# Attention preparation in another order, latents read straight from PSUM, late weights awaited inside the attention, first low key parts on GpSimd

## The chip, the cores and the metric

One Trainium2 chip, all 8 of its cores. Each core runs the same program on its own run of tokens (four cores to each of the two sequences), with no exchange between cores. The metric is the device time of the slowest core, in microseconds (us). Before the change it is 482.57 us (median of 3 runs, 481.48 to 482.61).

## The reference

The input is x of shape (2, 1024, 128). A layer norm is followed by an attention with 16 heads, added to x; then another layer norm and a two-layer local-attention stack, added as well. Cut to the attention:

```python
nq = _rms(x @ w_cq, g_qnorm)                  # 96 wide
q = concat([nq @ w_dq_nope, _rope(nq @ w_dq_rope)])          # 32 + 64 a head
ckv = _rms(x @ w_ckv, g_kvnorm)               # 32 wide
k1 = concat([ckv @ w_dk_nope, _rope(x @ w_krope) / N_HEAD])  # latent keys
kw = concat([..., _rope(x @ w_wink)]);  vw = x @ w_winv      # full keys, values
sel = the 32 tokens with the highest x @ w_imp; ks, vs from sel
out = g0*attn(q, k1, v1) + g1*attn(q, ks, vs) + g2*attn(q, kw, vw)
out @ w_proj
```

The three gates g come from a softmax over the mean of x @ w_gate. The stack that follows works on windows of 64 tokens and is not touched by the change.

## The kernel before

The program of a core has three blocks, one behind the other; a block begins on all engines when every engine has finished the block before it.

**The preparation** (function prepare, profile lines 76 to 374). The 1024 keys of a core lie in KT = 8 tiles of 128 tokens, its queries in the last QT = 3 tiles. `x` has 16 tiles, loaded in four chunks of four: chunks 0 and 1 are the core's own 1024 slots, chunks 2 and 3 the whole sequence, from which `yn` is made, used for the token choice and the gates. VectorE makes mean and variance (L162 to L167) and the normalised `y` (L173), TensorE transposes it into `yT` (L326). From `yT` TensorE makes the latents (L342, in PSUM banks 2 to 5) and the values V, one tile at a time (L352, banks 0 and 7 by turns). VectorE copies the latents to `z` and `zq` (L193, L196), rotates (L210 to L213) and normalises them (L215, L216), TensorE transposes `zk` and `zqn` (L360, L365). SyncE's queue issues all weight loads (L148 to L154), the last of them `wproj`, `wp`, `iota`, `cs2`, `wselk` and `wselv`, which only steps in the middle of the attention read; SyncE then waits for all of them before the block ends. GpSimd clears the padding rows of buffer 0 of `qp` and `kp` (L243, L245), then makes the low parts `wkl` (L250), `yTl` (L254) and the normalised `cN` (L256).

**The attention** (function latent_attention) follows ORDER, a list written by hand, over 8 pairs of heads; each engine walks the same list and takes its own part of every step. Operands are split into high and low parts, HI and LO. For four heads at a time the steps kA, kB, kt, kC rotate the keys in `ks`; `kh` (ScalarE, L751) makes the high parts, `kl` (VectorE, L903) the low parts, `kCl` (L907) those of the part without rotation. `ql` and `qBl` do it for the queries. SyncE's queue then copies them by DMA into the operand buffers of one pair: `qp` (L536, L539: 8 DMAs) and `kp` (L549: 6 DMAs). For the first group the queue's order is qp.0, kp.0, kp.1, qp.1, mt.0. kp.0 starts behind `k_hi`, `k_lo`, `k2_hi` and `kCl`:

```python
sp.wait_ge(S("k_hi"), 2 * g + 2)
sp.wait_ge(S("k_lo"), 2 * g + 2)
sp.wait_ge(S("k2_hi"), g + 1)
wait_read(sp, "kC", g)
```

The steps `mx` find the largest score of each row, `mt` (SyncE L557) puts it into `qp`, and the first step `S` (scores, TensorE L622 to L624) waits for that. ScalarE makes the exponentials (L770), GpSimd sums them (L847, L850). At its start SyncE clears the semaphores of the preparation and copies two rows into `kp` (L512); GpSimd clears the padding rows of buffer 1 of `kp` and `qp` (L820, L822).

**The later layers** follow, with a list of their own.

Of the kernel before, what the change touches and what calls it, by code (L numbers as in the profile page):

```python
# [18 lines left out]
F32 = mybir.dt.float32  # L19
# [4 lines left out]
P = 128  # L24
B, T, C = 2, 1024, 128
NCORES = 8
KT = T // P
QT = 3
# [47 lines left out]
def prepare(nc, ins, K, late, ps, S):  # L76
    NT = 2 * KT
    CH = 4
    EARLY = 6
    with ExitStack() as ctx:  # L80
        def sb(name, shape, dt=F32):
# [20 lines left out]
        z = sb("z", [P, KT, LAT])  # L102
        zq = sb("zq", [P, QT, QL])
# [17 lines left out]
        small = [(wlat[:], ins["w_lat"]), (cosn[:], ins["cos_keys"]), (cols[:], ins["cols"]), (kx1[QK:, :], ins["key_rows"]),  # L121
# [5 lines left out]
            (K["res"][:], ins["x_own"].rearrange("(t p) c -> p t c", p=P)),  # L127
            (late["wproj4"][:], w_proj.rearrange("(g p) c -> p g c", p=P)),
# [28 lines left out]
        @block.vector  # L157
        def _(dve):
# [10 lines left out]
            def normalise(c):  # L169
                dve.wait_ge(S("ln_rstd"), c + 1)  # L170
                for t in range(CH * c, CH * (c + 1)):
                    dst = y[:, t, :] if t < KT else late["yn"][:, t - KT, :]
                    dve.tensor_scalar(dst, x[:, t, :], mv[:, t, 0:1], rstd[:, t:t + 1], ALU.subtract, ALU.mult).then_inc(S("y_ready"), 1)  # L173


# [7 lines left out]
            for c in range(2, 4):  # L183
                statistics(c)
# [6 lines left out]
            for g in range(KT // 2):  # L191
                dve.wait_ge(S("lat_full"), g + 1)
                dve.tensor_copy(z[:, 2 * g:2 * g + 2, :], ps[:, 2 + g, :].rearrange("p (e n) -> p e n", e=2)[:, :, QL:QL + LAT]).then_inc(S("lat_copied"), 1)  # L193
            for j in range(QT):
                t = KT - QT + j
                dve.tensor_copy(zq[:, j, :], ps[:, 2 + t // 2, BANK // 2 * (t % 2):BANK // 2 * (t % 2) + QL]).then_inc(S("latq_copied"), 1)  # L196

            dve.wait_ge(S("squares"), 1)
            dve.tensor_reduce(ssq[:, 0:KT], sqk[:], AX.X, ALU.add).then_inc(S("ssq"), 1)
            dve.wait_ge(S("squares"), 2)  # L200
# [4 lines left out]

            x1, x2 = z[:, :, KVL:KVL + HALF], z[:, :, KVL + HALF:LAT]
# [8 lines left out]
            dve.tensor_tensor(zk[:, :, ROPE:], z[:, :, 0:KVL], rrms[:, 0:KT].unsqueeze(2).to_broadcast([P, KT, KVL]), ALU.mult).then_inc(S("zk"), 1)  # L215
            dve.tensor_tensor(zqn[:], zq[:], rrms[:, KT:].unsqueeze(2).to_broadcast([P, QT, QL]), ALU.mult).then_inc(S("zq"), 1)  # L216

            dve.wait_ge(S("weightsT"), 1)
            dve.wait_ge(S("diag_zero"), 2)
            for n, dst in enumerate((wdk_diag, late["diag"])):  # L220
                if n:
                    normalise(2)
                for r in range(4):
                    rows = slice(32 * r, 32 * r + 32)
                    dve.tensor_copy(dst[rows, :, rows], ps[rows, 6, P * n:P * (n + 1)].rearrange("p (g d) -> p g d", g=QUADS)).then_inc(S("diag"), 1)
            normalise(3)
# [5 lines left out]
            dve.wait_ge(S("v_full"), KT)  # L232
# [1424 lines left out]
```

## Time and profile before

| what | value |
|---|---|
| median of 3 runs | 482.57 us |
| the profiled execution's own time | 482.39 us |
| span of its slowest core (core 1) | 480.6 us |
| spans of the other cores | 473.2 to 479.0 us |
| TensorE busy | 405.2 us, 84% |
| VectorE busy | 335.7 us, 70% |
| ScalarE busy | 219.3 us, 46% |
| GpSimd busy | 251.6 us, 52% |

The span runs from the first to the last instruction of a core. The time of the execution is 1.8 us more than the longest span. Busy shares are means over stages that differ: the start of the program is served by loads, the attention by TensorE and GpSimd, the last layers by VectorE. All rows are of core 1 unless the group says otherwise.

### The profile page before, as it was taken

To read this page: it belongs to the slowest core of one execution; us is meant where nothing else is said; L and a number is where in the kernel's file an instruction comes from. 1 tells how busy PE (TensorE), PEld (TensorE's weight loads), DVE (VectorE), ACT (ScalarE), POOL (GpSimd) and SP (SyncE) were. 2 spreads that over 40 slices of the span, in tenths; PEclk is the share of its full clock that TensorE was granted. 3 is DMA by queue.
4 is the path that set the end of the run, shared out by engine and by line. 5 is a ranking of instruction groups with operands and counts; after the bars stand their busy time and mean duration, and the time that the engine had idled before them with its cause. 6 is when DMAs were issued, how large, how long until landed. Compare 5 with 4: busy or idle time off the path is not lost. (4 is left out here: it accounts for less than half of the span.)

```text
span 480.6 us, 7779 instructions; the slowest of 8 cores (473.2 to 480.6 us)
## 1 busy us (share of the span) xinstructions
PE 405.2 (84%) x2541; PEld 289.6 (60%) x2541; DVE 335.7 (70%) x797; ACT 219.3 (46%) x463; POOL 251.6 (52%) x223
## 2 busy tenths in 40 slices
PE   1758596969995999999999989998998677887795
PEld 1536274747765767767667767676775334764485
DVE  7585989796869669855858957447002499769974
ACT  2552401341262325454333553353543378877964
POOL 7326000594336817849917959867897645114110
PEclk9997999997997999999999999999999789999999
DMA  7690694000055171046270064090471020001100
GB/s 200 133 204 5 142 208 109 1 0 2 2 120 110 31 159 41 1 99 133 56 162 16 2 131 101 15 206 12 97 232 24 1 57 0 1 2 33 25 0 18
DMA packets 23480, 34.76 MB, mean 72 GB/s; under 512 B 9820, under 2 KB 16486, under 8 KB 21776
## 3 DMA queue, kind: packets, MB, share of 16 engines
q1 hardware_dynamic: 22240, 33.67, 32.3%
q10 hardware_dynamic: 1200, 0.59, 0.5%
q8 instruction: 21, 0.34, 0.3%
q14 instruction: 19, 0.16, 0.1%
HBM read 10.64 MB, written 0.20 MB: 23 GB/s over the span
## 5 line engine op out<-in xcount | busy, mean ns | idle before, releaser
L850 POOL TENSOR_TENSOR psum<-psum,prs 128x712 f32<-128x712 f32 (+2 forms) x96 | 148.4, 1561 | 17.9 <-ACT prs L770 13.8
L770 ACT ACTIVATE prs<-ps 128x712 f32<-128x712 f32 (+2 forms) x128 | 89.1, 697 | 135.7 <-PE ps L624 121.6
L918 DVE TENSOR_REDUCE whole<-ps 128x1 f32<-128x768 f32 (+2 forms) x84 | 80.2, 955 | 34.5 <-PE ps L603 33.3
L847 POOL TENSOR_TENSOR psum<-prs 128x712 f32<-128x712 f32 x16 | 27.7, 1749 | 97.8 <-ACT prs L770 49.6
L622 PE MATMUL ps<-qp,kH 128*128 128x356 f32 (+1 forms) x128 | 46.9, 367 | 7.0 <-issue 2.8
L640 PE MATMUL ps<-prs,cN 128*32 128x356 f32 (+2 forms) x256 | 45.9, 443 | 1.8 <-POOL prs L836 1.7
L640 PE MATMUL ps<-prs,V 128*32 128x356 f32 (+2 forms) x256 | 45.9, 443 | 0.0
L623 PE MATMUL ps<-qp,kp 128*128 128x356 f32 (+1 forms) x128 | 41.1, 321 | 0.0
L624 PE MATMUL ps<-qp,kH 128*128 128x356 f32 (+1 forms) x128 | 41.1, 321 | 0.0
L622 PE MATMUL ps<-qp,kp 128*128 128x356 f32 (+1 forms) x128 | 41.1, 321 | 0.0
L623 PE MATMUL ps<-qp,kL 128*128 128x356 f32 (+1 forms) x128 | 41.1, 321 | 0.0
L624 PE MATMUL ps<-qp,kp 128*128 128x356 f32 (+1 forms) x128 | 41.0, 321 | 0.0
L622 PEld LDWEIGHTS ps<-qp,kH 128*128 128x128 f32 x128 | 24.6, 193 | 25.6 <-issue 11.7
L602 PE MATMUL ps<-kH,qp 96*128 96x512 f32 (+2 forms) x48 | 21.2, 443 | 9.6 <-DVE last L920 5.2
L836 POOL TENSOR_SCALAR_AFFINE_SELECT prs<-prs 128x256 f32<-128x256 f32 (+1 forms) x48 | 21.6, 449 | 13.8 <-ACT prs L770 13.6
L1365 POOL TENSOR_TENSOR f_turned<-f_turned,f_sines 128x512 f32<-128x512 f32 x12 | 15.5, 1299 | 23.1 <-DVE f_sines L1412 23.1
L932 DVE TENSOR_TENSOR tO<-ps,tO 128x356 f32<-128x356 f32 x8 | 4.2, 525 | 33.3 <-ACT tO L778 27.6
L623 PEld LDWEIGHTS ps<-qp,kL 128*128 128x128 f32 x128 | 24.9, 195 | 1.1 <-issue 0.3
L624 PEld LDWEIGHTS ps<-qp,kH 128*128 128x128 f32 x128 | 24.8, 194 | 0.0
L623 PEld LDWEIGHTS ps<-qp,kp 128*128 128x128 f32 x128 | 24.8, 194 | 0.0
L622 PEld LDWEIGHTS ps<-qp,kp 128*128 128x128 f32 x128 | 24.8, 194 | 0.0
L624 PEld LDWEIGHTS ps<-qp,kp 128*128 128x128 f32 x128 | 24.8, 193 | 0.0
(276 smaller groups left out, 942.1 us busy)
## 6 DMA issues: line engine op xcount, KB each, us to landing
kp<-ks SPq DMA_DIRECT2D x48, 256.0 KB, 5.0
qp<-qs SPq DMA_DIRECT2D x32, 192.0 KB, 3.1
qp<-qs SPq DMA_DIRECT2D x32, 96.0 KB, 3.0
wqkv<-in_w_qkv SPq DMA_DIRECT2D x1, 1536.0 KB
f_vO<-f_vN SPq DMA_DIRECT2D x10, 128.0 KB, 2.3
cs<-in_cos_slots SPq DMA_DIRECT2D x4, 256.0 KB, 6.4
wk<-in_w_wink SPq DMA_DIRECT2D x1, 768.0 KB, 9.8
wselk<-in_w_selk SPq DMA_DIRECT2D x1, 768.0 KB, 9.7
```

The source lines that it names most:

```text
L602: pe.matmul(A[:, 0, BANK - w:BANK], q, keys[:, 0:w], start=True, stop=True)
L622: pe.matmul(o, kh, ql, start=True, stop=False)
L623: pe.matmul(o, kl, qh, start=False, stop=False)
L624: mm = pe.matmul(o, kh, qh, start=False, stop=True)
L640: mm = pe.matmul(ps[row:row + 32, OUT, lo:NQ], lhsT, prs[:, nth(u, i, e) % NPR, a, lo:], start=(i == 0), stop=(i == KT - 1))
L770: act.activation(prs[:, n % NPR, :, lo:], pair(k)[:, :, lo:NQ], ACT.Exp).then_inc(free[k], 1)
L836: pool.affine_select(out=d, in_=d, pattern=[[0, 2], [1, at + P - lo]], compare_op=ALU.is_ge, fill=0.0, base=lo - at, channel_multiplier=-1 ...
L847: pool.tensor_tensor(psum[b][:, e, :, lo:], prs[:, nth(u, 0, e) % NPR, :, lo:], tile[:, :, lo:], ALU.add).then_inc(S(f"summed{e}"), 1)
L850: pool.tensor_tensor(psum[b][:, e, :, lo:], psum[b][:, e, :, lo:], tile[:, :, lo:], ALU.add).then_inc(S(f"summed{e}"), 1)
L918: dve.tensor_reduce(whole[:, n:n + 1], scores[:, 0:2 * w - P], AX.X, ALU.max).then_inc(S("open_keys"), 1)
L932: dve.tensor_tensor(tO[u % 2][:, SKIP:], ps[:, OUT, SKIP:NQ], tO[u % 2][:, SKIP:], ALU.mult).then_inc(S("out_read"), 1)
L1365: pool.tensor_tensor(turned[i][t][:], turned[i][t][:], sines[i][t][:], ALU.add).then_inc(S(f"turned_{op[1]}"), 1)
```

## The change

Loads: the two later chunks of x go from ScalarE's queue to SyncE's, behind the small weights; `wlat` gets a semaphore of its own; six tensors (seven DMAs) get one that belongs to the attention, so the end of the preparation no longer waits for them, and each step that reads them waits instead. Latents: `z` and `zq` are gone, squares, rotation and normalisation read PSUM. Values: even tiles are evicted by ScalarE, odd ones by VectorE, and all but two are made behind the absorbed weights. `cN` goes to VectorE, `yn` to GpSimd. The padding rows of both buffers of `kp` and `qp` are cleared in the attention. Step `kl` of the first four heads goes from VectorE to GpSimd.

```diff
-def prepare(nc, ins, K, late, ps, S):
+def prepare(nc, ins, K, late, ps, S, A):
-    EARLY = 6
+    EARLY = 2
-        z = sb("z", [P, KT, LAT])
-        zq = sb("zq", [P, QT, QL])
-        small = [(wlat[:], ins["w_lat"]), (cosn[:], ins["cos_keys"]), ...
+        small = [(cosn[:], ins["cos_keys"]), ...
             (K["res"][:], ins["x_own"].rearrange("(t p) c -> p t c", p=P)),
+        ]
+        later_weights = [
             (late["wproj4"][:], w_proj.rearrange("(g p) c -> p g c", p=P)),
 ...
@@ sync engine of the preparation
+            sp.dma_start(wlat[:], ins["w_lat"]).then_inc(S("wlat_loaded"), 16)
             for dst, src in small:
                 sp.dma_start(dst, src).then_inc(S("small_loaded"), 16)
+            for c in range(2, 4):
+                sp.dma_start(x[:, chunk(c), :], x_v[:, chunk(c), :]).then_inc(S(f"x_loaded{c}"), 16)
             for dst, src in first:
                 sp.dma_start(dst, src).then_inc(S("first_loaded"), 16)
             for dst, src in weights:
                 sp.dma_start(dst, src).then_inc(S("weights_loaded"), 16)
+            for dst, src in later_weights:
+                sp.dma_start(dst, src).then_inc(A("late_weights"), 16)
             sp.wait_ge(S("weights_loaded"), WEIGHTS)
+
+        def latents(lo, hi, part=slice(2, 6)):
+            return ps[:, part, :].rearrange("p k (e n) -> p (k e) n", e=2)[:, :, lo:hi]
@@ vector engine of the preparation
+            def diagonal(n, dst):
+                dve.wait_ge(S("weightsT"), 1)
+                dve.wait_ge(S("diag_zero"), 2)
+                for r in range(4):
+                    ...
+            def values_out(t):
+                dve.wait_ge(S("odd_values"), t // 2 + 1)
+                dve.tensor_copy(V[:, t, :], ps[:, 7, :]).then_inc(S("odd_kept"), 1)
-            for c in range(2, 4):
-                statistics(c)
-            for g in range(KT // 2):
-                dve.wait_ge(S("lat_full"), g + 1)
-                dve.tensor_copy(z[:, 2 * g:2 * g + 2, :], ps[:, 2 + g, :]...).then_inc(S("lat_copied"), 1)
-            for j in range(QT):
-                ...
-                dve.tensor_copy(zq[:, j, :], ps[...]).then_inc(S("latq_copied"), 1)
-            x1, x2 = z[:, :, KVL:KVL + HALF], z[:, :, KVL + HALF:LAT]
+            x1, x2 = latents(QL + KVL, QL + KVL + HALF), latents(QL + KVL + HALF, QL + LAT)
-            dve.tensor_tensor(zk[:, :, ROPE:], z[:, :, 0:KVL], rrms[...]...
-            dve.tensor_tensor(zqn[:], zq[:], rrms[...]...
-            (four copies of wdk_diag, normalise(2), four copies of diag, normalise(3))
+            dve.tensor_tensor(zk[:, :, ROPE:], latents(QL, QL + KVL), rrms[...]...
+            dve.tensor_tensor(zqn[:], latents(0, QL)[:, KT - QT:, :], rrms[...]...
+            dve.tensor_tensor(K["cN"][:], latents(QL, QL + KVL), rrms[...]...
+            diagonal(0, wdk_diag)
+            values_out(1)
+            diagonal(1, late["diag"])
+            values_out(3)
+            for c in range(2, 4):
+                statistics(c)
+            values_out(5)
             (two differences kL1)
-            dve.wait_ge(S("v_full"), KT)
-            dve.tensor_copy(V[:, KT - 1, :], ps[:, 7, :]).then_inc(S("last_values"), 1)
+            values_out(7)
@@ GpSimd of the preparation
-            for n, tile in enumerate((K["qp"][0], K["kp"][0])):
-                pool.memset(tile[QK:].bitcast(F32), 0.0).then_inc(S("rows_cleared"), 1)
-                pool.wait_ge(S("rows_cleared"), n + 1)
-            pool.memset(K["qp"][0][QK:QK + 2]..., 1.0).then_inc(S("query_rows"), 1)
-            pool.tensor_tensor(K["cN"][:], z[:, :, 0:KVL], rrms[...]...
+            for c in range(2, 4):
+                pool.wait_ge(S("ln_rstd"), c + 1)
+                for t in range(CH * c, CH * (c + 1)):
+                    pool.tensor_scalar(late["yn"][:, t - KT, :], x[:, t, :], mv[:, t, 0:1], rstd[:, t:t + 1], ALU.subtract, ALU.mult).then_inc(S("yn_ready"), 1)
@@ scalar engine of the preparation (order before, order after)
-  x2, x3 loads, roots 0 1, yT 0 1, roots 2 3, wqnT, wkh x3, squares of z and zq, V0, rrms, yTh 0 1, V1 to V5,
-  kx1/kH1 of both halves, nqT, wq, V6
+  roots 0 1, yT 0 1, yTh 0 1, squares from PSUM, wqnT, rrms, wkh x3, V0, kx1/kH1 of both halves, V2, nqT, wq,
+  roots 2 3, V4, V6
@@ tensor engine of the preparation (order before, order after)
-  y transposes, weight transposes, latents, values 0 to 5, zk and zqn transposes, absorbed weights, values 6 7
+  y transposes, latents, weight transposes, zk and zqn transposes (behind zk, zq and cN), values 0 1,
+  absorbed weights, values 2 to 7 (each from 2 on behind the eviction of the same bank two before)
@@ attention, sync engine
-            key_rows(0)
-            sp.wait_ge(S("rows_cleared"), 2)
-            key_rows(1)
+            for b in range(2):
+                sp.wait_ge(S("rows_cleared"), b + 1)
+                key_rows(b)
@@ attention, tensor engine: at wvo, selv, selk, selw; vector engine: at wps, rank, selr
+                            pe.wait_ge(S("late_weights"), LATE_WEIGHTS)
@@ attention, GpSimd
-            for tile in (kp[1], qp[1]):
+            for n, tile in enumerate(kp + qp):
                 pool.memset(tile[QK:].bitcast(F32), 0.0).then_inc(S("rows_cleared"), 1)
-                pool.wait_ge(S("rows_cleared"), 1 if tile is kp[1] else 2)
-            pool.memset(qp[1][QK:QK + 2, :, :, HI, :]..., 1.0).then_inc(S("rows_set"), 1)
+                pool.wait_ge(S("rows_cleared"), n + 1)
+            for n, tile in enumerate(qp):
+                pool.memset(tile[QK:QK + 2, :, :, HI, :]..., 1.0).then_inc(S("rows_set"), 1)
+                pool.wait_ge(S("rows_set"), n + 1)
             for step in STEPS:
                 op, u = step[0], step[1]
-                if op == "S":
+                if op == "kl" and u == 0:
+                    for n, s in enumerate((X2, X1)):
+                        pool.wait_ge(S("k_hi"), n + 1)
+                        pool.tensor_tensor(KS[s][:, LO, :], KS[s][:, LO, :].bitcast(F32), KS[s][:, HI, :].bitcast(F32), ALU.subtract).then_inc(S("k_lo"), 1)
+                elif op == "S":
@@ attention, vector engine
-                elif op == "kl":
+                elif op == "kl" and u:
```

## Rows read from the trace of the kernel before

**Rows 1.** Cores: span from first to last instruction, mean granted TensorE clock.

```profile
core 3: 479.0 us, clock 0.957
```

**Rows 2.** Waits of SyncE's queue: us in total, times, longest us.

```profile
SPq L80 <- DMA wselv<-in_w_selv: 9.5, 1, 9.5
```

**Rows 3.** DMA issues of 0 to 45 us: count, KB, median us to landing.

```profile
res<-in_x_own SPq DMA_DIRECT2D x1, 192.0 KB, 8.5
```

**Rows 4.** Timeline, end of preparation, start of attention: start us, us, what, idle before.

```profile
22.00 0.43 SPq L154 DMA_DIRECT2D res<-in_x_own  x1
...
34.12 0.69 DVE L233 COPY V<-ps 128x512 f32<-128x512 f32 x1
36.90 3.51 POOL L820 MEMSET kp<- 32x4096 f32 x1 [9.72 <-POOLq L80]
...
40.46 2.65 POOL L820 MEMSET qp<- 32x3072 f32 x1
```

**Rows 5.** Timeline of core 3: the same end, the start, and its kp copies.

```profile
32.87 0.69 DVE L233 COPY V<-ps 128x512 f32<-128x512 f32 x1
33.89 0.88 PE L571 MATMUL ps<-res,ident 128*128 128x384 f32 x2 [2.93 <-PEq L80]
...
52.49 14.11 SPq L549 DMA_DIRECT2D kp<-ks  x12
```

**Rows 6.** Timeline, SyncE's queue from qp.0 on, and the first score matmul.

```profile
50.40 1.38 SPq L536 DMA_DIRECT2D qp<-qs  x2
...
56.38 14.00 SPq L549 DMA_DIRECT2D kp<-ks  x12
...
77.48 55.52 SPq L557 DMA_DIRECT2D qp<-mT  x8
...
81.42 0.40 PE L622 MATMUL ps<-qp,kH 128*128 128x356 f32 x1 [2.77 <-issue]
```

**Rows 7.** Timeline, VectorE on the first queries and keys.

```profile
48.49 0.95 DVE L877 TENSOR_TENSOR qs<-qs 128x768 fp32r<-128x768 f32 x1
...
52.56 2.36 DVE L903 TENSOR_TENSOR ks<-ks 128x1024 fp32r<-128x1024 f32 x2
...
54.84 1.22 DVE L907 TENSOR_TENSOR ks<-ps,ks 128x1024 fp32r<-128x1024 f32 x1
```

**Rows 8.** Groups of instructions, GpSimd: busy us, mean ns of one, idle before.

```profile
L250 POOL TENSOR_TENSOR wkl<-wk,wkh 128x512 fp32r<-128x512 f32 x3 | 3.7, 1268 | 8.4 <-ACT wkh L290 8.4
```

**Rows 9.** Timeline of the preparation: what its chain is made of.

```profile
7.29 0.91 DVE L162 BATCH_NORM_STATS2 stats<-x 128x6 f32<-128x128 f32 x4
...
8.22 1.37 POOL L245 MEMSET qp<- 2x1536 f32 x1
...
8.67 0.96 DVE L167 TENSOR_SCALAR var<-mv 128x4 f32<-128x4 f32 x1
...
11.86 0.60 ACT L283 ACTIVATE yT<-ps 128x512 f32<-128x512 f32 x1 [0.30 <-PE ps L326]
...
12.38 0.17 DVE L167 TENSOR_SCALAR var<-mv 128x4 f32<-128x4 f32 x1
...
14.51 0.15 DVE L186 TENSOR_SCALAR gqs<-cols 96x1 f32<-96x1 f32 x1 [0.71 <-DMA wdv<-in_w_dv]
...
16.22 4.31 PE L342 MATMUL ps<-wlat,yT 128*128 128x96 f32 x16
...
22.57 0.42 DVE L210 TENSOR_TENSOR ra<-z,cosn 128x256 f32<-128x256 f32 x1
...
23.75 2.67 POOL L254 TENSOR_TENSOR yTl<-yT,yTh 128x512 fp32r<-128x512 f32 x2 [2.01 <-ACT yTh L300]
23.82 1.48 DVE L210 TENSOR_TENSOR ra<-z,cosn 128x256 f32<-128x256 f32 x1
...
29.38 1.11 PE L371 MATMUL ps<-wdk_diag,wqnT 128*96 128x128 f32 x8
...
30.33 1.88 PE L352 MATMUL ps<-wwinv,yT 128*128 128x512 f32 x4
```

More of the change, by code:

```diff
@@ L214, in _ @@
             dve.wait_ge(S("rrms"), 1)
[L215 to L226, printed above, removed]
+            dve.tensor_tensor(zk[:, :, ROPE:], latents(QL, QL + KVL), rrms[:, 0:KT].unsqueeze(2).to_broadcast([P, KT, KVL]), ALU.mult).then_inc(S("zk"), 1)
+            dve.tensor_tensor(zqn[:], latents(0, QL)[:, KT - QT:, :], rrms[:, KT:].unsqueeze(2).to_broadcast([P, QT, QL]), ALU.mult).then_inc(S("zq"), 1)
+            dve.tensor_tensor(K["cN"][:], latents(QL, QL + KVL), rrms[:, 0:KT].unsqueeze(2).to_broadcast([P, KT, KVL]), ALU.mult).then_inc(S("cN"), 1)
+            diagonal(0, wdk_diag)
[5 more added lines that the diff above has]
+            values_out(5)
             for c in range(2):
@@ L260, in _ @@
             act.dma_start(ident[:], ins["ident"]).then_inc(S("ident_loaded"), 16)
-            for c in range(2, 4):
-                act.dma_start(x[:, chunk(c), :], x_v[:, chunk(c), :]).then_inc(S(f"x_loaded{c}"), 16)
             act.preload_act_table_set("natural_log_exp_and_others")
@@ L316, in _ @@
             act.activation(wq[0:QL, :, 3, :], ps[0:QL, 2, :].rearrange("l (g n) -> l g n", n=P), ACT.Copy).then_inc(S("wq"), 1)
-            for t in range(EARLY, KT - 1):
+            for c in range(2, 4):
+                root_of_variance(c)
+            for t in range(4, KT, 2):
                 values_out(t)
@@ L328, in _ @@
                     mm.then_inc(S("yT_full"), 1)
+            pe.wait_ge(S("wlat_loaded"), 16)
+            for t in range(KT):
+                if t % CH == 0:
+                    pe.wait_ge(S("yT"), t // CH + 1)
+                lo, at = 0 if t >= KT - QT else QL, BANK // 2 * (t % 2)
+                mm = pe.matmul(ps[:, 2 + t // 2, at + lo:at + QL + LAT], yT[:, P * t:P * (t + 1)], wlat[:, lo:QL + LAT], start=True, stop=True)
+                if t % 2:
+                    mm.then_inc(S("lat_full"), 1)
             pe.wait_ge(S("small_loaded"), SMALL)
@@ L336, in _ @@
             mm.then_inc(S("weightsT"), 1)
-            for t in range(KT):
-                if t % CH == 0:
-                    pe.wait_ge(S("yT"), t // CH + 1)
-                lo, at = 0 if t >= KT - QT else QL, BANK // 2 * (t % 2)
-                mm = pe.matmul(ps[:, 2 + t // 2, at + lo:at + QL + LAT], yT[:, P * t:P * (t + 1)], wlat[:, lo:QL + LAT], start=True, stop=True)
-                if t % 2:
-                    mm.then_inc(S("lat_full"), 1)
             def values(t):
@@ L348, in values @@
                     pe.wait_ge(S("first_loaded"), 16 * len(first))
+                if t == 1:
                     pe.wait_ge(S("wqnT"), 1)
                 if t >= 2:
-                    pe.wait_ge(S("v"), t - 1)
-                pe.matmul(ps[:, 7 * (t % 2), :], yT[:, P * t:P * (t + 1)], wwinv[:], start=True, stop=True).then_inc(S("v_full"), 1)
-            for t in range(EARLY):
-                values(t)
+                    pe.wait_ge(S("odd_kept" if t % 2 else "even_kept"), t // 2)
+                pe.matmul(ps[:, 7 * (t % 2), :], yT[:, P * t:P * (t + 1)], wwinv[:], start=True, stop=True).then_inc(S("odd_values" if t % 2 else "even_values"), 1)
             pe.wait_ge(S("zk"), 1)
-            pe.wait_ge(S("latq_copied"), QT)
+            pe.wait_ge(S("zq"), 1)
+            pe.wait_ge(S("cN"), 1)
             for t in range(KT):
@@ L366, in _ @@
             mm.then_inc(S("nq_full"), 1)
+            for t in range(EARLY):
+                values(t)
             pe.wait_ge(S("diag"), 4)
```

67 lines of the change are left out of this document (32 added, 35 removed).

## The prediction

> **What bounds the kernel now.** I read the spans of the cores, the waits of SyncE's queue, the timeline of the first 100 us engine by engine, and the same stretch on core 3. The profiled execution took 482.39 us; its longest span is core 1's 480.6, so 1.8 us lie around the span, and it stands 0.2 under the median of 482.57. Core 3 is next with 479.0 [rows 1].
>
> Core 1's preparation ends in a wait of 9.5 us for the load of wselv [rows 2], which no step needs before the middle of the attention. VectorE's last preparation work ends at 34.12 + 0.69 = 34.81, the attention starts at T0 = 36.90 [rows 4]. So the late loads cost core 1 about 1.8 us, no more. On core 3 VectorE ends at 33.56 and the attention starts at 33.89 [rows 5]: there the engines are the bound, and a block starts 0.33 us behind them.
>
> From then on the reader is to watch SyncE's queue. It begins qp.0 at 50.40, kp.0 and kp.1 at 56.38, the row maxima at 77.48, and the first score matmul follows at 81.42 [rows 6]. It issues copies without a gap: what moves the start of kp.0 moves the first score by the same amount, 25.04 us later, and the attention behind it. kp.0 starts 19.48 us after T0 on core 1 and 52.49 - 33.89 = 18.60 us after it on core 3 [rows 4 to 6]. So the change has two terms: where T0 goes, and where kp.0 goes relative to T0.
>
> **Term 1, T0.** Removed from before the chain: GpSimd's memsets of qp and kp. While the one of 8.22 to 9.59 ran, a VectorE step of 4 elements took 0.96 us; alone it takes 0.17 [rows 9]. The two x chunks that competed with the first ones come later, too. The second chunk's statistics began at 7.29; they can't begin before the first chunk is through, at about 5.65. I take 5.65 and keep 7.3 as the other end. Then, in order:
> - statistics to variance 1.38 (7.29 to 8.67) and 0.17: 7.2;
> - normalise, transpose, evict: 9.63 (end of the blocked step) to 12.46 (end of L283) is 2.83: 10.0 [rows 9];
> - latents 4.31, of which the first half overlaps the eviction of the second: 13.5. This group was at 16.22 to 20.53, so 7 us are won here, and the copies to z are gone;
> - squares twice about 0.43: 14.4. VectorE stands before them in its own queue at the small weights, which came at 14.5, and has three small steps: 15.0;
> - four reductions and scalings 1.1, rotation 6 x 0.42, three normalisations 3 x 0.42: 19.8. The last of them is cN, which is added to VectorE; zk, zqn and cN read PSUM.
>
> Here the added waits take back what was won. TensorE had six of eight value products done by this point and now has none: 11 transposes 1.6, values 0 and 1 (0.94 each by 1.88 for two), absorbed weights 1.11, values 2 and 3: 26.3 [rows 9]. VectorE evicts value 3 (0.69): 27.0, and only then takes the statistics of the two later chunks, 2 x 1.4: 29.8. ScalarE's roots of them (0.4) stand ahead of its eviction of value 4 (0.6): 30.8. That eviction holds value 6, and 7 is behind it: 1.9, then 0.69: 33.4. With 0.33 to the start, T0 = 33.7 on core 1 and, its chain being a tenth or two shorter, 33.6 on core 3. Hidden beside this: wkl and yTl on GpSimd (done by 25) and its eight new steps for yn. Those are behind the roots; the trace has no such step. From below they cost nothing, from above a two-input step of 512 elements, 1.27 [rows 8], each, which would end near 40; a quarter of the elements is nearest to a quarter of it, and with a fixed part I take 0.45: done by 32, hidden. The remaining weights end with res, landed at 22.00 + 8.5 = 30.5 [rows 3, 4]; SyncE issues two more loads before it, 1 us at most, still hidden by 1.9.
>
> Term 1 is -3.2 on core 1 and -0.3 on core 3. Its ends: everything early by 1.7 (statistics sooner, small weights sooner), T0 = 32.0; second chunk as late as before, T0 = 35.3.
>
> **Term 2, kp.0 after T0.** GpSimd now clears four tiles and sets two: 2 x 3.51 + 2 x 2.65 [rows 4] + 2 x 1.37 [rows 9], with five gaps of 0.05: 15.3 us. Behind that in its queue stand the two subtractions of kl.0, 128x1024 each. 128x512 takes 1.268 [rows 8], so 2 x 2.54 = 5.1. Their inputs are there (VectorE could start its own at 52.56 - 36.90 = 15.66 after T0 [rows 7]; core 3 earlier), so k_lo is complete at 20.4 and kp.0 starts at 20.5. From below, if the subtractions took what VectorE's 2.36 for both took, 17.7, and kp.0 would stay where it is, behind qp.0; from above, with each held once by a VectorE step, 22.6.
>
> VectorE is freed of 2.36 us and gains nothing: its next step kCl waits for ScalarE's k2_hi and starts at 54.84 [rows 7] in both cases, that is 17.9 after T0. qp.0's copies end at 56.2, 19.3 after T0, so SyncE waits a new 1.2 us. Term 2 is +1.0 on core 1 (20.5 against 19.5) and +1.9 on core 3 (against 18.6).
>
> The Trainium skill, page "SBUF — State Buffer", section "SBUF: two separate sides", says that VectorE and GpSimd share a port pair as an exclusive lock, but that a VectorE step with two SBUF inputs is held only against a GpSimd step that reads SBUF. By that rule the memsets would not hold ql.0 and kt.0, and Term 2 stays as summed. The trace shows the lock (0.96 against 0.17 beside a memset; 1.48 against 0.42 beside yTl) but no two-input step beside a memset.
>
> The other edits are free: the waits for late_weights stand 9 us and more after T0, when the loads, issued as before, have landed (by 36.90 on core 1); the cleared rows of kp arrive 3.5 and 7.1 us after T0, SyncE needs them before qp.0, 12 us after it.
>
> **Sum.** Core 1: 480.6 - 3.2 + 1.0 = 478.4. Core 3: 479.0 - 0.3 + 1.9 = 480.6. The slowest core is then where it was; some of core 3's length may be chance of this execution, so I take 0.2 off the 482.4 that this gives: 482.2 us.
>
> **Rivals.**
> - *Faster: the preparation ends earlier than my sum.* T0 = 32.0 on all cores: core 3 gets -1.9 + 1.9 and stays at 479.0, core 1 goes to 476.7; 480.8 us. For it: seven us are really won up to the latents. Against it: the tail from 19.8 on is a chain of waits, most of them added. A variant is that kl.0 doesn't bind (GpSimd quicker than rows 8 say): core 3 at 478.7, 480.5 us. Together 0.30.
> - *Slower: memsets hold two-input steps.* ql.0 starts 11.6 us after T0 [rows 4, 7], at least 10.3 with TensorE quick, and GpSimd clears qp from 9.8 to 12.5. If VectorE is held, ql.0 ends at 13.4, qBl and half of kt.0 at 15.4, the other half meets the last memset and ends at 17.4; kl.0 then runs 17.4 to 22.5, kp.0 at 22.6, 2.1 us later than forecast: core 3 at 482.7, 484.5 us. For it: a step of one input was held so. It decides wherever ql.0 comes before 12.5. Chance 0.15.
> - *Slower: T0 is 35.3* (the second chunk as late as ever, or yn long on GpSimd): core 3 +1.4 + 1.9, 482.3, 484.1 us. Chance 0.10.
> - Forecast: 0.45.
>
> A measurement of this kernel can tell about 0.3% (1.45 us) from no change. The first rivals lie beyond that on the fast side, the two slow ones beyond it on the other: faster 0.30, same 0.45, slower 0.25. The range leaves out the far parts of both: 479.4 to 484.7.
>
> **What would show it.** T0 near 33.7 on all cores, with TensorE's values 6 and 7 and an eviction by VectorE last; latents done by 14; SyncE waiting for GpSimd before kp.0, 20.5 us after T0; L877 at 0.95 us beside a memset (1.5 or more means the slow rival). The forecast is wrong if kp.0 starts less than 19 us after T0, or if the first score does not lie 25 us behind it.

## The result: 485.01 us, 0.57% slower

| | before | after |
|---|---|---|
| median of 14 runs each | 482.28 us | 485.01 us (482.7 to 488.5) |
| ratio | | 1.0057, 95% interval 1.0035 to 1.0079 |
| profiled execution | 482.39 us | 485.95 us |
| its longest span | core 1, 480.6 us | core 4, 484.2 us |

The ratio leaves out the executions in which the cores of one die were slowed as a whole (488.5 us is one of them). The time lies 0.3 us above the range of the forecast, on its slow side. The cores of the profiled execution after, from first to last instruction, with the mean granted clock of TensorE:

```profile
core 1: 480.6 us, clock 0.957
core 2: 479.5 us, clock 0.904
...
core 4: 484.2 us, clock 0.947
...
core 6: 471.9 us, clock 0.964
```

Core 1 is as long as before. Cores 2 and 3 had a granted clock of 0.81 for 137 us between 28 and 188; they come up again under "What the body does". To see where the others went, I read five marks on each core of both executions and took the mean over the eight. "Body" is from the first score to the start of the later layers.

| mean of 8 cores, us | before | after | difference |
|---|---|---|---|
| T0, start of the attention | 34.78 | 36.17 | +1.39 |
| kp.0 behind T0 | 18.91 | 20.16 | +1.25 |
| first score behind kp.0 | 25.10 | 24.82 | -0.28 |
| first score | 78.79 | 81.15 | +2.36 |
| body of the attention | 291.84 | 292.01 | +0.17 |

So the loss is there before the first score, and both of its parts are losses. **T0**, in the timeline of core 1 after (start, duration, engine, line, operation, idle before it and its releaser), which answers to [rows 4]:

```profile
9.86 3.22 PE L329 MATMUL ps<-wlat,yT 128*128 128x96 f32 x16
...
28.37 6.92 POOL L253 TENSOR_SCALAR yn<-x,mv,rstd 128x128 f32<-128x128 f32 x8 [3.82 <-ACT rstd L264]
...
32.23 0.69 DVE L191 COPY V<-ps 128x512 f32<-128x512 f32 x1 [1.39 <-PE ps L348]
...
35.61 7.08 POOL L823 MEMSET kp<- 32x4096 f32 x2 [0.31 <-POOLq L80]
35.65 1.59 PE L566 MATMUL ps<-res,ident 128*128 128x384 f32 x2 [3.46 <-PEq L80]
```

The latents are done at 13.1, against 20.5 before [rows 9]; VectorE's last eviction is done at 32.92. But GpSimd works on yn until 35.29 and the attention begins right behind it, while TensorE has stood idle for 3.46 us. On all eight cores T0 lies 0.35 us behind GpSimd's last yn. Each of the eight takes 0.87 us.

**kp.0**, in the timeline of the same core, answering to [rows 6, 7]:

```profile
42.75 5.36 POOL L823 MEMSET qp<- 32x3072 f32 x2
...
46.91 0.95 DVE L885 TENSOR_TENSOR qs<-qs 128x768 fp32r<-128x768 f32 x1
...
48.17 2.80 POOL L826 MEMSET qp<- 2x1536 f32 x2
...
51.10 4.67 POOL L833 TENSOR_TENSOR ks<-ks 128x1024 fp32r<-128x1024 f32 x2
...
55.83 13.70 SPq L544 DMA_DIRECT2D kp<-ks  x12
...
80.75 0.40 PE L617 MATMUL ps<-qp,kH 128*128 128x356 f32 x1 [1.82 <-issue]
```

GpSimd leaves its memsets at 50.97, makes kl.0 until 55.77, and SyncE issues kp.0 at 55.83, 20.18 us behind T0. In the waits of SyncE's queue (us in total, times, longest) the new wait stands:

```profile
SPq L488 <- POOL ks L833: 1.1, 1, 1.1
```

Core 4 is later than the rest in the preparation already. Its windows (us, busy TensorE with its instructions, granted clock, DMA share, GB/s) show an idle stretch while VectorE rotates and normalises, and behind it the lower of the two levels, 1.2 GHz:

```profile
16.00:20.00 4.00, 0.00 (x0) 0.93 0.41 64
20.00:24.00 4.00, 3.74 (x13) 0.50 0.72 146
...
32.00:36.00 4.00, 2.70 (x3) 0.63 0.36 138
```

Its first four products for values 0 and 1 take 3.62 us; core 1, which has the fall too but for a shorter time (clock 0.75 in 20 to 24), takes 2.58. Before that, core 4 is already 0.74 us behind core 1 at the first reduction (14.58 against 13.84), and the last step of the rotation, beside GpSimd's wkl, takes 1.50 us there instead of 0.43. Together these make most of the 3.1 us by which the statistics of the late chunks (29.55 against 26.45) and yn behind them come later: T0 is 38.74. The last four products take 3.55 us instead of 1.98, but they stand behind the statistics and delay only VectorE's last eviction, which is done before yn.

### The profile page after: what moved, and what is told of

Same layout as the page of the kernel before. It is cut to its first block and busy times, and to the rows that moved or that the text cites. A ratio compares the mean times of both kernels' runs of the same rounds, so it can differ in the third digit from the quotient of the medians.

```text
span 484.2 us, 7772 instructions; the slowest of 8 cores (471.9 to 484.2 us)
## 1 busy us (share of the span) xinstructions
PE 408.9 (84%) x2541; PEld 290.8 (60%) x2541; DVE 327.8 (68%) x784; ACT 217.3 (45%) x460; POOL 262.3 (54%) x232
## 3 DMA queue, kind: packets, MB, share of 16 engines
q1 hardware_dynamic: 23296, 34.19, 31.9%
## 5 line engine op out<-in xcount | busy, mean ns | idle before, releaser
L635 PE MATMUL ps<-prs,cN 128*32 128x356 f32 (+2 forms) x256 | 45.4, 439 | 1.9 <-POOL prs L844 1.8
L635 PE MATMUL ps<-prs,V 128*32 128x356 f32 (+2 forms) x256 | 45.4, 439 | 0.0
L617 PEld LDWEIGHTS ps<-qp,kH 128*128 128x128 f32 x128 | 24.9, 194 | 27.4 <-issue 11.9
```

The source lines that it names most:

```text
L617: pe.matmul(o, kh, ql, start=True, stop=False)
L635: mm = pe.matmul(ps[row:row + 32, OUT, lo:NQ], lhsT, prs[:, nth(u, i, e) % NPR, a, lo:], start=(i == 0), stop=(i == KT - 1))
```

## The experiments

All ran against the kernel before; a ratio is to that kernel, beside the same run, with its 95% interval. The runs were made in several groups, each beside the kernel before, which took 482.1 to 483.8 us in them, so ratios compare better than times: runs 1 to 4 ran beside one of 482.86 us, runs 5 to 7 and 9 beside 483.77, runs 8 and 10 beside 482.13, run 11 beside 482.16, run 12 beside 482.61. The kernel after was measured once, beside 482.28. Two theories come from the profile: Y, yn on GpSimd ends the preparation; K, kl.0 on GpSimd makes kp.0 late.

**Run 1, early statistics.** The kernel after, with

```diff
+            for c in range(2, 4):
+                statistics(c)          # ahead of the wait for the squares
             x1, x2 = latents(...)
             dve.wait_ge(S("squares"), 2)
 ...
             values_out(3)
-            for c in range(2, 4):
-                statistics(c)
```

and ScalarE's two roots moved up right behind rrms.

> The kernel after, but VectorE takes the statistics of the two later x chunks ahead of its wait for the squares, and ScalarE their roots right behind rrms. Theory Y (the eight yn steps on GpSimd, 6.9 us from 28.4 on, end the preparation; the roots ahead of value 4 hold the values): yn then starts behind yTl at 24.6 and ends at 31.5, values no longer wait for roots, the attention starts near 32.0 on core 1 instead of 35.6, kp.0 and the first score 3.6 us sooner; time 3 to 3.5 us below the kernel after, ratio to before 0.998 to 1.000. Rival W (the weights still in flight end the preparation): yn ends as early, but the start stays above 34, ratio 1.003 or more.

Measured: 484.12 us, ratio 1.0037 (1.0015 to 1.0058). T0 falls from 36.17 to 33.18 in the mean and now follows VectorE, which ends at 32.85; GpSimd ends at 30.37. The first score comes 2.90 us earlier than in the kernel after, but the time falls by 0.9 only: the body takes 293.87. The two ratios, 1.0057 and 1.0037, have overlapping intervals, and the 0.998 to 1.000 expected were missed. Theory Y holds for T0; that earlier scores are worth as much at the end does not.

**Run 2, kl.0 back on VectorE.** The kernel after, with

```diff
-                if op == "kl" and u == 0:
-                    ... pool.tensor_tensor(KS[s][:, LO, :], ...)
 ...
-                elif op == "kl" and u:
+                elif op == "kl":
```

> The kernel after, with step kl of the first four heads back on VectorE. Theory K (GpSimd's two subtractions, 4.66 us, hold kp.0): kp.0 starts right behind the copies of qp.0, 19.1 us after the attention's start instead of 20.2, the first score 1.1 us sooner; ratio to before 1.003 to 1.004. Rival: if something else holds kp.0 (kCl, which VectorE then starts later), it stays at 20.2 and the ratio at 1.0057.

Measured: 486.7 us, ratio 1.0094 (1.007 to 1.0118). kp.0 goes from 20.16 to 19.04 behind T0, as theory K has it, and yet the ratio is no lower than the kernel after's 1.0057: the body takes 296.06, and the 1.003 to 1.004 expected were missed.

**Run 3, both of these.**

> The kernel after with both edits: early statistics and kl.0 on VectorE. Theory Y + K: start near 32.0, kp.0 19.1 us behind it, the first score 4.6 us sooner than after, 2.1 us sooner than before; ratio to before 0.995 to 0.997, better than both kernels. If either term hides the other, the ratio is that of the single edit.

Measured: 481.67 us, ratio 0.9989 (0.9968 to 1.001). T0 33.61, kp.0 17.64 behind it, first score 76.40, 2.4 us ahead of the kernel before; body 294.81, 3 us longer. The expectation (0.995 to 0.997) was missed, but the loss of the change, 1.0057, is gone: the two steps together account for it, although undoing one of them alone changed the ratio by -0.2% (run 1) and +0.4% (run 2), both inside the intervals.

kp.0 was expected 19.1 us behind T0, as in run 2. The difference is the granted clock at the start of the attention. Core 1 of run 2 (T0 37.73) and of run 3 (T0 33.37), windows as above:

```profile
38.00:40.00 2.00, 2.00 (x6) 0.56 0.03 8
```

```profile
34.00:36.00 2.00, 2.00 (x9) 1.00 0.58 218
```

In run 2 TensorE stands idle for 3.45 us ahead of T0, as in the kernel after, and its first products run at half the clock; in run 3 it stands for 1.05 us and they don't. The kernel before has this fall on all eight cores (kp.0 18.1 to 19.4 us behind T0). In run 9 it has gone from two cores, and only there does kp.0 come after 17.4 to 17.5 us. So where T0 ends and what kp.0 costs behind it are not independent terms.

**Run 4, kl.0 on GpSimd alone.** The kernel before, with only this edit of the change.

> The kernel before, with only step kl of the first four heads moved to GpSimd. Its memsets at the start of the attention are the old three, over 7.7 us after the start. Theory K (the slower subtraction is the price, whatever stands ahead in GpSimd's queue, since k_hi comes only 15.6 us after the start): GpSimd subtracts from 15.7 to 20.4 us after the start, kp.0 at 20.5 instead of 19.5, ratio 1.002. Rival M (the four memsets and two settings ahead of it, 15.3 us, are what delays it): no delay here, kp.0 as before, ratio 1.000.

Measured: 482.28 us, ratio 0.9999 (0.9969 to 1.003). kp.0 goes to 20.14 behind T0 (+1.23), the first score to 79.62 (+0.83), the body takes 290.91 (-0.93). K's size is right on the path to the first score. It is not seen in the time, whose interval of 1.5 us to either side could not show it.

**Run 5, yn on VectorE.** The kernel after, with

```diff
             values_out(5)
+            for c in range(2, 4):
+                dve.wait_ge(S("ln_rstd"), c + 1)
+                for t in range(CH * c, CH * (c + 1)):
+                    dve.tensor_scalar(late["yn"][:, t - KT, :], x[:, t, :], mv[:, t, 0:1], rstd[:, t:t + 1], ALU.subtract, ALU.mult)...
```

> The kernel after, with the eight normalisations yn of the two later chunks made by VectorE, right behind its eviction of value 5, instead of by GpSimd. Theory (yn on GpSimd ends the preparation): on core 1 VectorE then works 29.56 + 8 x 0.26 = 31.7, the two differences 1.28, the last eviction 0.69, end 33.6, and the attention starts at 34.0 instead of 35.65; in the mean over the cores T0 goes from 36.17 to about 34.5, and the first score from 81.15 to about 79.5. The time falls by these 1.65 us, to 483.4, if the attention behind it stays as long as in the kernel after (292.0 from the first score to the end of it), and by less if an earlier first score is partly given back, as in the run with early statistics. Rival (something else ends the preparation, such as the loads): T0 stays above 35.5 and the time at 485.

Measured: 484.17 us, ratio 1.0018 (0.9995 to 1.0041). GpSimd ends at 24.44; T0 is 35.24 in the mean, 0.93 earlier and not 1.65, because VectorE now ends it (34.92), and on core 1 its second eviction, of value 3, was 2 us later in this execution than in that of the kernel after (27.84 against 25.84; the granted clock from 20 to 24 us was 0.50 against 0.75). Y in its direction, the size missed. The ratio falls by 0.4%, 1.9 us, while the first score comes only 0.6 us earlier (80.55): the body is 0.6 us shorter in this execution (291.4), with six cores free of the two losses described next.

**What the body does.** In runs 1 to 3 two stages were longer than before. The second, between the maxima of pairs 2 and 3, is left to the end of the account. The first, between the row maxima of pairs 5 and 6, takes 31.6 to 31.9 us on all cores of the kernel before and 33.3 on seven of eight of the kernel after. (In run 2 a third stage is longer still: from the first score to the maxima of pair 1 it takes 47.7 us in the mean, against 45.7 before.) Core 1 after, windows as above, then core 5 after, which is the one without the loss:

```profile
278.70:280.70 2.00, 0.40 (x8) 1.00 0.46 94
280.70:282.70 2.00, 1.61 (x13) 0.68 0.95 198
282.70:284.70 2.00, 2.00 (x8) 0.50 0.96 200
```

```profile
277.90:279.90 2.00, 0.39 (x8) 1.00 0.46 94
279.90:281.90 2.00, 1.61 (x16) 1.00 0.93 195
281.90:283.90 2.00, 2.00 (x14) 1.00 0.95 200
```

The same work and the same idle stretch, in which TensorE waits 1.7 us for GpSimd's last probabilities of pair 4; behind it the clock falls to 1.2 GHz for some 3.4 us on one core and stays at 2.4 on the other.

Some cores differ in yet another way. Core 2 after, then core 0 after:

```profile
125.00:135.00 10.00, 10.00 (x77) 0.81 0.01 2
```

```profile
125.00:135.00 10.00, 10.00 (x85) 1.00 0.07 16
```

Cores 2 and 3 of the kernel after, 2, 3, 6 and 7 of run 2 and 4 to 7 of run 3 had this clock of 0.81, between the two levels, for 134 to 146 us between 27 and 192. The stage up to the maxima of pair 1 took 45.7 to 49.2 us on them, against 45.2 to 45.4 on cores 0, 1, 5, 6 and 7 of the kernel after, and the next one less, as shown under "The hold". It is not what makes the change slow: over the 13 executions of the kernel after that its ratio counts, the cores with a mean clock near 0.90 ended after 480.1 us in the mean, the others after 480.4. In run 1 cores 0 and 1 had it for 85 us of the later layers, which took 110 us there and 105.8 to 107.0 on the others; those two are the longest of that execution, and the mean over the cores up to the later layers is free of it. In the profiled executions of runs 5 to 12 it came on two cores only, for 13 us ahead of the first score.

**Run 6, kC.3 made twice.** The kernel after, with TensorE work ahead of that idle stretch:

```diff
-                    for c in range(2):
+                    for c in range(4 if step == ("kC", 3) else 2):
+                        c = c % 2
                         keys = slice(BANK * c, BANK * (c + 1))
```

> The kernel after, with the six products of step kC.3 made twice (the second time with the same result), 1.4 us of TensorE work ahead of an idle stretch of 1.7 us that ends when GpSimd has placed the last probabilities of pair 4. Theory (behind this idle stretch the granted clock falls to half for 3.4 us, which makes the stage from pair 5's to pair 6's maxima 33.3 us instead of 31.7): the idle stretch shrinks to some 0.3 us, the clock stays at 1.00 there, the stage takes 31.7 us on all cores, and the time is 1.5 us less than the kernel after, 483.5. Rival (the fall has nothing to do with the idle stretch, or TensorE's extra work is itself on the path): the stage takes 33.3 us or more, the time is 485 or 486.

Measured: 483.52 us, ratio 0.9995 (0.9975 to 1.0015). The stage takes 31.6 to 31.8 us on all eight cores, and the window behind the stretch has its clock (core 1):

```profile
272.80:274.80 2.00, 1.62 (x25) 1.00 0.47 95
274.80:276.80 2.00, 1.61 (x16) 1.00 0.94 198
```

1.4 us of useless work makes the stage 1.5 us shorter, and the time is 1.5 us less than the kernel after's; by the ratios it is 3.0 us less, and part of either may lie between the two groups.

**Run 7, run 3 with kC.3 made twice.**

> The kernel after, with VectorE's statistics of the later chunks moved up, step kl.0 back on VectorE, and step kC.3 made twice. The first two alone gave 481.67 us, 2.4 us earlier at the first score than the kernel before, with an attention that took 3 us longer. Theory (half of these 3 us is the fall of the clock behind the idle stretch of pair 4): 480.2 us, faster than both kernels. Rival (no effect): 481.7.

Measured: 480.37 us, ratio 0.9921 (0.9893 to 0.995). The stage takes 31.6 to 31.9 us on all cores.

**Run 8, the kernel before with kC.3 made twice.**

> The kernel before, with the six products of step kC.3 made twice and nothing else. Theory (the repeated products only keep the clock from falling, and cost nothing since TensorE waits there for GpSimd anyway): in the profiled executions of the kernel before, the stage of pairs 5 to 6 took 31.6 to 31.9 us without a fall on all cores, so it stays there, and the time stays within 0.2% of the kernel before. If the kernel before has the fall in some executions that were not profiled (with the late loads awaited in the attention it had it on 5 of 8 cores), the time is up to 0.7 us less. Rival (the repeated products shorten the stage by other means): the stage goes to 30.2 us and the time falls by 1.5.

Measured: 482.35 us, ratio 1.0004 (0.9981 to 1.0026); the stage stays at 31.6 to 31.8. Where the clock does not fall, the extra products neither cost nor give.

**Run 9, only the late weights awaited in the attention.**

> The kernel before, with only this part of the change: the last seven weight loads have a semaphore of the attention, the preparation doesn't wait for them, and the steps that read them wait instead. Theory (engines end the preparation on most cores): T0 falls from 36.9 to 35.2 on core 1 and stays where the engines ended it, 0.7 us in the mean at most, and the time falls by 0 to 0.7 us from 482.3. For the attention body: if the added waits are what makes it longer in the kernels with the change, then the stage from pair 2's to pair 3's maxima takes 34.3 us instead of 33.3, and that of pair 5 to pair 6 33.3 instead of 31.7, and the time is 484 or more; if they are innocent, both stages stay at 33.3 and 31.7.

Measured: 482.45 us, ratio 0.999 (0.9967 to 1.0013). Pair 2 to pair 3 stays at 33.3; pair 5 to pair 6 is 33.2 or 33.3 on five cores and 31.6 to 31.8 on three. So the fall does not need the changed preparation; the same kernel has it on some cores and not on others, and so has the kernel before with the edits of wps in runs 11 and 12 (three and four cores). Counted over all traces, the kernel after, runs 1 to 3 and the kernel after in run 12 have it on 37 of 40 cores, run 5 on two of eight, and the six kernels that make kC.3 twice on none of 48.

**Run 10, four fillers ahead of the first score** (run 7 with `fl.14 fl.15 fl.16 fl.17` between `kA.1:0` and `S.0.0.0:2`).

> The kernel with early statistics, kl.0 on VectorE and kC.3 made twice (480.37 us), with four more filler products (0.41 us each, result unused, as the eleven that stand there) between kA.1 and the first score of pair 0. There TensorE is idle for 3.1 us on the cores where the clock then falls to half for 3.4 us (first score to first sum of probabilities 8.35 us, 3 of 8 cores), and for 1.9 us on one where it does not (6.7 us). Theory (an idle stretch of this length brings the fall): the idle stretch is 1.5 us or less, the fall behind it is gone on all cores, 6.7 us everywhere, first score to the end of the attention 292.6 instead of 293.2 in the mean, the time 0 to 1 us less than 480.4. Rival (the fall comes from elsewhere, or the fillers hold the first score up): 8.3 us on some cores still, or a first score later than 21.22 + 3.95 us behind kp.0, and 480.4 or more.

Measured: 480.7 us, ratio 0.9942 (0.9905 to 0.9979). The stage behind the first score takes 6.7 to 7.0 us on all cores instead of 8.35 on three of them, so the fall there is gone; but on four cores the fillers hold the first score up by 0.3 to 0.4 us, and the time is that of run 7 within the intervals.

**The hold.** Between the maxima of pairs 1 and 2 the kernel before takes 42.5 to 44.6 us on all cores, the kernel after too, save for cores 2 and 3 (39.9) and core 6 (37.1). Cores 0 and 6 after, timeline:

```profile
140.65 8.36 POOL L858 TENSOR_TENSOR psum<-psum,prs 128x712 f32<-128x712 f32 x5
...
142.98 6.58 DVE L970 TENSOR_SCALAR wp<-wp,scale 128x1024 f32<-128x1024 f32 x1
...
150.75 0.69 PE L597 MATMUL ps<-kH,qp 96*128 96x384 f32 x1 [5.24 <-DVE last L928]
```

```profile
139.97 10.56 POOL L858 TENSOR_TENSOR psum<-psum,prs 128x712 f32<-128x712 f32 x6
...
142.33 1.62 DVE L970 TENSOR_SCALAR wp<-wp,scale 128x1024 f32<-128x1024 f32 x1
...
145.13 0.44 PE L597 MATMUL ps<-kH,qp 96*128 96x384 f32 x1 [0.21 <-DVE last L928]
```

The step wps (VectorE, L970) scales `wp` once. Beside GpSimd's row of additions it lasts 6.58 us, until half a us behind the end of the row at 149.01, and TensorE stands for 5.2 us; or it gets in and lasts 1.62. It took 6.6 us on all eight cores before and on five of eight after. The three that got in are not alike. On cores 2 and 3, whose clock was 0.81, it began at 148.42 and 147.82 and took 1.45 and 1.47; the two stages up to the maxima of pair 2 took 87.5 us together there, against 88.0 on the held cores 0, 1 and 7, so nothing was gained. Only core 6 gained: 82.3. In all traces in which wps is a one-input step of VectorE it was held on 84 of 86 cores at full clock and on none of the ten at 0.81.

**Run 11, wps as a step of two inputs**, in the kernel before (first) and in run 7:

```diff
-                    dve.tensor_scalar(wp[:], wp[:], late["scale"][:, 0:1], None, ALU.mult)
+                    dve.tensor_tensor(wp[:], wp[:], late["scale"][:, 0:1].unsqueeze(2).to_broadcast([P, PAIRS, C]), ALU.mult)
```

> The kernel before, with VectorE's step wps (wp scaled by the gate, 128x1024, once) written as a product of two inputs in SBUF (tensor_tensor with the scale broadcast) instead of a tensor_scalar of one. In the profiled executions that step took 6.6 us on all 8 cores of the kernel before, while GpSimd added up psum without a pause, and TensorE then stood for 5.2 us waiting for VectorE; on the cores of the kernel after on which it took 1.5 or 1.6 us, it began in another phase of GpSimd's row of additions. Theory H (the one-input step is held until GpSimd pauses, a two-input step isn't): it takes 1.2 us on all cores, the stage from pair 1's to pair 2's maxima 36.8 to 37.1 us instead of 42.5 to 44.6, as on the one core of the kernel after (core 6) and of the variant with kC.3 made twice (core 1) where it was not held, and the time falls by 5 to 6 us, to 477. Rival (the stage is bound by GpSimd's sums anyway, which end no earlier): the stage loses 2 us at most, the time is 480 or more.

> The kernel with early statistics, kl.0 on VectorE and kC.3 made twice (480.37 us), with the same rewriting of wps as a step of two inputs. Theory H: the step takes 1.2 us on all cores, the stage from pair 1's to pair 2's maxima 36.8 us instead of 42.8, and the time falls by 5 to 6 us, to 475. Rival: 478.5 or more.

Measured: 483.23 us, ratio 1.0033 (1.0002 to 1.0065), and 479.79 us, ratio 0.9957 (0.993 to 0.9985). The step was held as before; core 1 of the first:

```profile
141.53 7.11 DVE L961 TENSOR_TENSOR wp<-wp,scale 128x1024 f32<-128x1024 f32 x1
...
149.83 0.69 PE L602 MATMUL ps<-kH,qp 96*128 96x384 f32 x1 [5.71 <-DVE last L920]
```

Theory H falls: two inputs are no protection here. By the Trainium skill, page "SBUF — State Buffer", section "SBUF: two separate sides", a VectorE step with two SBUF inputs is held only against a GpSimd step that reads SBUF; memsets don't, these additions do. The trace agrees on both sides: L885 took 0.95 us beside a memset, this step 7.11 beside additions.

**Run 12, wps on ScalarE**, in the kernel before, the kernel after and run 7:

```diff
-                    dve.tensor_scalar(wp[:], wp[:], late["scale"][:, 0:1], None, ALU.mult).then_inc(S("output_scaled"), 1)
+                elif op == "wps":
+                    wait_read(act, "wvo", 0)
+                    act.wait_ge(S("scales"), 4)
+                    act.activation(wp[:], wp[:], ACT.Copy, scale=late["scale"][:, 0:1]).then_inc(S("output_scaled"), 1)
```

> The kernel before, with the step wps (wp scaled by the gate, 128x1024, once) made by ScalarE. As a product of two inputs on VectorE it took 7.1 us on 7 of 8 cores and 2.15 us on one, where the stage from pair 1's to pair 2's maxima was 38.0 us instead of 42.9: VectorE is held beside GpSimd's additions of psum, which read SBUF, in either form. Theory H2 (any VectorE step that needs both inputs' or one input's worth of SBUF at the shared side is held until GpSimd's row of additions pauses; ScalarE isn't): the step takes 1.0 us of ScalarE, the stage takes 36.8 to 37.5 us on all cores, and the time falls by 5 to 6 us from 482.2, to 476.7. Rival (ScalarE, which feeds GpSimd with probabilities in this stage, becomes late by it or the stage is bound by GpSimd's sums): 480 or more.

> The kernel after, with wps made by ScalarE. If what makes the change's time vary from core to core and execution to execution is this hold (6.6 us on 5 of 8 cores of its profiled execution, 1.5 us on 3), the stage from pair 1's to pair 2's maxima takes 37 us on all cores. The slowest cores were held ones, so the time falls by 5 us, from 485.0 to 480, and against the kernel before with the same step on ScalarE it stays 2 to 4 us slower: 2.4 us by the later first score (81.15 against 78.79 us in the mean) and up to 2.5 us by the fall of the clock behind pair 4 (33.3 against 31.7 us) and the later landing of kp.3 (34.3 against 33.3 us). Rival (the loss of the change came from the hold): the two come out within 1 us of each other.

> The kernel with early statistics, kl.0 on VectorE and kC.3 made twice, with wps made by ScalarE. Theory H2: the stage from pair 1's to pair 2's maxima takes 37 us on all cores instead of 42.8, the time falls by 5 to 6 us from 480.4, to 475. Rival: 478.5 or more.

| kernel, wps on ScalarE | time, us | ratio | pairs 1 to 2, us | body, us |
|---|---|---|---|---|
| before | 477.72 | 0.9899 (0.9868 to 0.993) | 37.3 to 39.1 | 287.16 |
| after | 478.36 | 0.991 (0.9885 to 0.9935) | 36.3 to 37.9 | 287.55 |
| run 7 | 472.95 | 0.9793 (0.9769 to 0.9817) | 36.2 to 36.9 | 286.81 |

Core 1 of the last, beside the same row of additions:

```profile
137.85 10.15 POOL L860 TENSOR_TENSOR psum<-psum,prs 128x712 f32<-128x712 f32 x6
...
140.72 1.14 ACT L802 ACTIVATE wp<-wp,scale 128x1024 f32<-128x1024 f32 x1
```

The step lasts 1.14 us and nobody waits. The last kernel beats the kernel before by 2.1% (four executions, 1.8 to 2.3%), and its time is 12 us below the kernel after's. With the hold gone from both, after stays 2.6 us longer than before in the mean end of the profiled cores (475.40 against 472.77), nearly the 2.9 us by which its first score is later (81.81 against 78.91). But the profiled execution of after is the slowest of the six that its ratio counts; over all that the two ratios count (six each) the cores' mean ends are 474.5 and 473.4, 1.1 us apart. In the medians it is 0.64 us, which the intervals can't tell from nothing. So the 2 to 4 us that I expected there were not measured, and what was named for the rival (within 1 us of each other) was. Why is open: that the hold alone makes the loss doesn't fit the profiled executions, as it held eight cores before and five after.

## Why the prediction was wrong

- **What bounds the kernel now** held as far as the first score: it follows kp.0 by 24.9 us on core 1 (25.04 forecast). "And the attention behind it" by the same amount holds in the mean of these two executions (body +0.17), and that by luck: the stage of the hold is 2.1 us shorter in the mean, as three cores got in, and the stages from pair 5 to 6, from pair 2 to 3 and up to pair 1 are 1.4, 0.8 and 0.4 longer. Runs 1 to 4 moved the body by -0.9 to +4.2 us against the kernel before. What sits in it are things that each core has or has not: the hold of wps (5 us), the fall of the clock behind pair 4 (1.5), one behind the first score (1.6), and on some cores the clock of 0.81. The prediction had one time for all of it.
- **Term 1, the early part**, held: latents done at 13.1 (13.5 forecast), VectorE's last eviction done at 32.92 (33.4).
- **Term 1, yn on GpSimd, is the step that failed.** "With a fixed part I take 0.45: done by 32, hidden." It takes 0.87, so the eight take 6.92 us and not 3.6 behind the same roots; they end at 35.29 and nothing hides them. T0 is 35.65 on core 1 and 36.17 in the mean instead of 33.7; that is 2.5 of the 2.8 us by which the forecast of 482.2 was missed, if all else is as forecast. The bounds were right (0 and 1.27); the inner value came from dividing a 512-element row by four, and the step is of another form, with two per-partition operands that the row had not (that these are what costs is not shown). Its own rival, "T0 is 35.3, yn long on GpSimd", gave 484.1 us and had a chance of 0.10: with 1.4 us of cover between 32 and the end of the chain, and a price known only between 0 and 1.27, it should have been among the likeliest. Runs 1 and 5 take yn off the end of the preparation and T0 falls, so this cause of the late T0 is shown. Run 1 shows that the place, not only the price, was at fault: with the statistics done 14 us earlier (14.6 instead of 28.9 on core 1) the same steps begin right behind yTl, run from 23.78 to 30.01 and are hidden, and T0 is 33.18 in the mean.
- **Term 1, the clock.** The "chain of waits, most of them added" was summed at full clock, 1.88 us for values 0 and 1. It ran partly at half: 2.58 us on core 1, and 3.62 on core 4, which set the time.
- **Term 2** held: kp.0 20.13 to 20.22 us behind T0 on all cores (20.5 forecast), memsets 15.2 in sum (15.3), kl.0 4.67 (5.1). Against the kernel before it is +0.74 on core 1 and +1.54 on core 3 (+1.0 and +1.9). What it left out is that the distance before, 18.60 and 19.48, contained the fall of the clock at T0, as run 3 shows with 17.64.
- **Late weights and padding rows**: nothing, as forecast; run 9 gives 0.999 for the first.
- **The slow rival of the memsets** is refuted by L885 at 0.95 us.
- **The faster rivals** needed T0 at 32.0 or kl.0 not binding; neither came.

The sum for the mean of the cores: T0 +1.39, kp.0 +1.25, its way to the score -0.28, body +0.17, makes +2.5. The later layers are 0.5 us shorter, so the cores' mean ends lie 2.1 us apart (477.0 and 479.1), the ends of the slowest cores 3.6; the medians of all executions differ by 2.7. How much of this is one or the other step at the end of the program is known only for both together (run 3): single steps moved the time by less than the first score, or the other way.

Open is what decides, on a given core, whether the clock falls behind the same idle stretch. Open too is the stage between pairs 2 and 3: there VectorE's kA.2 waits for the copies of kp.3. SyncE issues the last ones at the same time behind the maxima in both kernels (5.6 us before them to 0.2 us behind); kA.2 starts 4.5 us behind the maxima on all cores before, 3.9 to 4.1 us on four and 5.4 to 5.6 us on four cores after. It costs up to 1.1 us, also in the fastest kernel (34.4 us against 33.3 before). It is not bound to the change: in run 4 kA.2 starts after 4.1 us on all cores and the stage takes 32.9, in run 5 after 4.0 us and 32.8 to 33.0 on six of eight. What sets it is not known.

## What to carry to other kernels

A step moved to an engine "with room" needs a price for its own form and, more, a look at what it stands behind there: yn was late because its input was late, and moving the statistics ahead of a wait brought T0 3 us earlier. When an earlier start doesn't come through at the end, compare the stages core by core, and look for one instruction whose duration has two values; a scaling of 1.5 us that was held for 6.6 was worth more than the whole change. Take such one-off VectorE steps in SBUF off VectorE where GpSimd works in rows, to ScalarE for one. An idle stretch of TensorE ahead of dense work can be worth filling, where the filler ends before what it waits for: run 6's did, run 10's held the first score up and gained nothing.

## What the hardware showed

- A VectorE step in SBUF beside GpSimd's unbroken additions waited through more than three of them (6.58 us from its start to its end, an addition taking 1.7), not for one, whether it had one input (1.45 to 1.62 us when it got in) or two (2.15). On core 6 it got in 2.36 us behind the start of the row, on core 0 it did not at 2.33; on core 2 it got in at 0.82.
- Another VectorE step there has two durations as well: the comparison of two rows on one partition (L976 before, `wq<-wq`, 1x1024), beside GpSimd's sums, took 1.52 us on core 6 of the kernel before and 3.1 to 3.2 on the other seven. No run moved it, so what it is worth isn't known.
- GpSimd's tensor_scalar with two per-partition operands took 0.87 us for 128x128 in the kernel after and 0.78 in run 1, its tensor_tensor for 128x1024 2.33 us.
- Behind one and the same wait of TensorE (1.7 us, for GpSimd's probabilities) the granted clock went to 1.2 GHz for some 3.4 us on seven cores of the kernel after and stayed at 2.4 GHz on the eighth, with the same instructions in the 2 us ahead of it (windows of cores 1 and 5).
- A step wps of 128x1024 on ScalarE took 1.14 to 1.15 us beside the same additions, on all 24 cores of run 12.
